# Tiles of x without columns of ones, and a chunk's columns 32 elements apart instead of 2

### What does this kernel compute?

```
def conv(X, weights, bias):            # 15 ways to map a matrix to a matrix:
    for i, blocks in enumerate(PARTITIONS):
        Y += einsum(...)               # X, its transpose, its diagonal, row sums, column sums,
    return Y + sum(bias)               # trace, total; each spread back and mixed by 16x16 weights

x = x + conv(_gn(x), L0_conv_weights, L0_conv_bias)
...                                    # L1, L2
x = x + conv(_gn(x), L3_conv_weights, L3_conv_bias)
```

### What does the change do?

The columns of ones are no longer part of x in HBM. Each slot's tile is 2048 elements of data followed by 32 ones, written once at the start by VectorE. In a tile the 32 positions of one column now lie side by side, so the 64 (or 65) columns of a chunk are 32 elements (128 B) apart; before they were 2 elements (8 B) apart. One DMA brings two runs of 8192 B per partition instead of one of 16512 B. The rows that are transposed are read 16 elements apart instead of side by side. VectorE's and GpSimd's patterns over a tile become plain, and GpSimd's copies, additions and masks that were in two instructions are one. `k_col` moves into `far_sum`.

```
-EIGHT = 2 * DATA + COLS
-EIGHTS = RANGE // SUB // 2
-TILE = EIGHTS * EIGHT
 HALF = RANGE // WROWS
+FULL = WIDE * HALF
+TILE = FULL + HALF
...
         def chunk(s, e, k, marked):
-            eight, odd = divmod(k // COLS, 2)
-            at = DATA if odd and marked else DATA + COLS if odd else 0
-            wide = WIDE + 1 if marked else WIDE
-            first = (2 * s + e) * TILE + eight * EIGHT + at
-            return early[:, first:first + wide * COLS].rearrange("p (i b) -> p i b", b=COLS)[:, :, k % COLS]
-        def four_rows(s, e, k):
-            first = (2 * s + e) * TILE + k // 2 * EIGHT + k % 2 * (DATA + COLS)
-            return early[:, first:first + DATA]
+            first = (2 * s + e) * TILE
+            return early[:, first:first + (TILE if marked else FULL)].rearrange("p (i k) -> p i k", k=HALF)[:, :, k % COLS * HALF // COLS + k // COLS]
+        def two_rows(s, e, k):
+            first = (2 * s + e) * TILE
+            return early[:, first:first + FULL].rearrange("p (i k) -> p i k", k=HALF // COLS)[:, :, k]
...
         def rows_of(s, e, lo=0, hi=BLK):
-            got = early[lo:hi, (2 * s + e) * TILE:]
-            return bass.AP(got.tensor, got.offset, [list(got.ap[0]), [COLS, WIDE], [EIGHT, EIGHTS],
-                                                    [DATA + COLS, 2], [1, COLS]])
+            first = (2 * s + e) * TILE
+            return early[lo:hi, first:first + FULL].rearrange("p (w k) -> p w k", k=HALF)
...
-                pair, to = bands[d // pairs_per_band][d % pairs_per_band], early[:, s * 2 * TILE:(s + 1) * 2 * TILE]
+                pair = bands[d // pairs_per_band][d % pairs_per_band]
+                to = early[:, s * 2 * TILE:(s + 1) * 2 * TILE].rearrange("p (e w) -> p e w", e=2)[:, :, 0:FULL]
                 if d < pairs - 1:
                     sp.dma_start(to, pair).then_inc(v_in[s], 16)
...
-                for e in range(2):
-                    last = nc.gpsimd.tensor_tensor(total[:, :, e], total[:, :, e], got[:, :, e, e:e + WIDE], ALU.add)
-                last.then_inc(gram_added, 1)
+                nc.gpsimd.tensor_tensor(gram_all, gram_all, got[:, :, 0:WIDE], ALU.add).then_inc(gram_added, 1)
...
-                for odd in range(2):
-                    last = nc.gpsimd.tensor_tensor(
-                        to[:, odd], got[:, :, :, odd],
-                        mask[:, :, odd].unsqueeze(1).to_broadcast([HALF, WIDE, EIGHTS, COLS]), ALU.mult)
-                last.then_inc(far_masked, 1)
+                nc.gpsimd.tensor_tensor(to, got, mask, ALU.mult).then_inc(far_masked, 1)
...
             nc.vector.memset(warm_zeros, 0.0).then_inc(warm_cleared, 1)
+            ones_of = early[:, :].rearrange("p (s w) -> p s w", w=TILE)[:, :, FULL:]
+            nc.vector.memset(ones_of, 1.0).then_inc(ones_built, 1)
...
-                nc.vector.tensor_reduce(part_sum[:, t % sums].rearrange("p h c -> p c h"), rows_of(s, e), AX.XYZ,
+                nc.vector.tensor_reduce(part_sum[:, t % sums].rearrange("p h c -> p c h"), rows_of(s, e), AX.X,
                                         ALU.add).then_inc(summed, 1)
```

More of the change, by code:

```diff
@@ L59 @@
 EPS = 1e-5
+ROW_AT = np.arange(HALF).reshape(HALF // COLS, COLS).T.reshape(-1)
 U_, V_, E_, B_, P_, Q_ = (slice(CH * k, CH * k + CH) for k in range(6))
@@ L108, in lay_out_band @@
     b[:, i, i] = 0.0
-    data = np.zeros((PARTS, tiles_per_range, BLK, EIGHTS, 2, PAIR, WROWS, COLS), np.float32)
+    data = np.zeros((PARTS, tiles_per_range, BLK, PAIR, WROWS, HALF), np.float32)
     row, p = np.arange(HALF)[:, None], np.arange(HALF)[None]
@@ L121, in lay_out_band @@
                     blk = np.roll(blk, HALF * g, axis=2)
[L122 to L127, removed]
+                    data[g, t, :, k * CH:(k + 1) * CH, h] = blk[:, ROW_AT].transpose(2, 0, 1)
+    pairs = data.reshape(-1, 2, BLK, FULL).transpose(0, 2, 1, 3)
+    return np.ascontiguousarray(pairs)
 def lay_out_strips(a, b):
@@ L268, in constants @@
         "v_own": (part[:, None] % WROWS == np.arange(WROWS)).astype(np.float64),
-        "far": (np.arange(HALF) > part[:, None] % HALF).astype(np.float64),
+        "far": (ROW_AT > part[:, None] % HALF).astype(np.float64),
         "kept_order": (part[:, None] == (part % DATA % (WROWS * COLS) * PAIR + part // (WROWS * COLS))[None]),
@@ L441, in build @@
         k_all = rs[0:1, :, :].rearrange("p r f -> p (r f)")[:, 0:BLK]
-        k_col = sb("k_col", [BLK, 1])
+        k_col = far_sum[:, 0, 0:1]
         ones = col_sum[0:1, :, :].rearrange("p b c -> p (b c)")
@@ L504, in build @@
         matrices_in, biases_in = sem("matrices_in"), sem("biases_in")
-        mean_cleared, warm_cleared = sem("mean_cleared"), sem("warm_cleared")
+        mean_cleared, warm_cleared, ones_built = sem("mean_cleared"), sem("warm_cleared"), sem("ones_built")
         dia_cleared, opposite_built, dia_built = sem("dia_cleared"), sem("opposite_built"), sem("dia_built")
@@ L538, in _ @@
                 else:
-                    sp.dma_start(to[:, 0:TILE], pair[:, 0:TILE]).then_inc(v_in[s], 16)
-                    sp.dma_start(to[:, TILE:], pair[:, TILE:]).then_inc(last_in, 16)
+                    sp.dma_start(to[:, 0], pair[:, 0]).then_inc(v_in[s], 16)
+                    sp.dma_start(to[:, 1], pair[:, 1]).then_inc(last_in, 16)
                 if d == PAIR_SLOTS - 1:
@@ L579, in add_octet @@
             def add_octet(q):
-                got = stage[:, q % 2].rearrange("p (m e) w -> p m e w", e=2)
-                total = gram_all.rearrange("p (m e) w -> p m e w", e=2)
+                got = stage[:, q % 2]
                 pool.wait_ge(gram_staged, q + 1)
-                rows = row_sum[:, q * REGIONS:(q + 1) * REGIONS].rearrange("p (m e) -> p m e", e=2)
-                for e in range(2):
-                    last = nc.gpsimd.tensor_copy(rows[:, :, e], got[:, :, e, 0 if e else WIDE])
-                last.then_inc(rows_added, 1)
+                nc.gpsimd.tensor_copy(row_sum[:, q * REGIONS:(q + 1) * REGIONS], got[:, :, WIDE]).then_inc(rows_added, 1)
                 if q == octets - 1:
@@ L611, in mask_far @@
                 got = rows_of(0, 0, lo, lo + HALF)
-                mask = c("far")[lo:lo + HALF].rearrange("p (e o b) -> p e o b", o=2, b=COLS)
-                to = far_rows[lo:lo + HALF].rearrange("p (o w e b) -> p o w e b", o=2, w=WIDE, b=COLS)
-                for odd in range(2):
-                    last = nc.gpsimd.tensor_tensor(
-                        to[:, odd], got[:, :, :, odd],
-                        mask[:, :, odd].unsqueeze(1).to_broadcast([HALF, WIDE, EIGHTS, COLS]), ALU.mult)
-                last.then_inc(far_masked, 1)
+                mask = c("far")[lo:lo + HALF].unsqueeze(1).to_broadcast([HALF, WIDE, HALF])
+                to = far_rows[lo:lo + HALF].rearrange("p (w k) -> p w k", k=HALF)
+                nc.gpsimd.tensor_tensor(to, got, mask, ALU.mult).then_inc(far_masked, 1)
             def add_far(r):
@@ L833, in _ @@
                         far_sum[lo:lo + HALF].rearrange("p h c -> p c h"),
-                        far_rows[lo:lo + HALF].rearrange("p (o w i) -> p w o i", o=2, w=WIDE), AX.XY,
+                        far_rows[lo:lo + HALF].rearrange("p (w k) -> p w k", k=HALF), AX.X,
                         ALU.add).then_inc(far_summed, 1)
@@ L867, in _ @@
             dve.wait_ge(gram_reduced, 1)
[L868 to L871, removed]
+            got = stage[:, (octets - 1) % 2]
+            link(nc.vector.tensor_reduce(gram_all[:, 0], got[:, :, 0:WIDE].rearrange("p m w -> p w m"), AX.X, ALU.add))
             link(tt(gram[:, :], gram[:, :], gram_all[:, 0], ALU.add))
@@ L947, in _ @@
             dve.wait_ge(rows_ready, 1)
-            link(nc.vector.tensor_copy(k_col[:, :], ps[:, 2, 64:65]))
-            nc.vector.tensor_scalar(row_term[:, :], ps[:, 3, 0:own_groups + KEPT_GROUPS], k_col[:, :], None, ALU.add).then_inc(row_term_done, 1)
+            link(nc.vector.tensor_copy(k_col, ps[:, 2, 64:65]))
+            nc.vector.tensor_scalar(row_term[:, :], ps[:, 3, 0:own_groups + KEPT_GROUPS], k_col, None, ALU.add).then_inc(row_term_done, 1)
             dve.wait_ge(row_term_done, 1)
@@ L1016, in turn @@
                         last = nc.tensor.transpose(turned_groups(q, b)[:, k],
-                                                   four_rows(t // 2 % PAIR_SLOTS, t % 2, 4 * b + k), ident)
+                                                   two_rows(t // 2 % PAIR_SLOTS, t % 2, 4 * b + k), ident)
                     last.then_inc(turned, 1)
@@ L1026, in _ @@
             pe.wait_ge(const_in, 16)
+            pe.wait_ge(ones_built, 1)
             for t in range(tiles):
```

### What does the profiler show before the change?

One profiled execution on the slowest core, in us unless ns is written; L12 is line 12 of the kernel. 1 busy time (PEld: TensorE's weight loads), 2 busy tenths in 40 slices (PEclk: granted clock), 3 DMA queues, 4 the chain that ended last, 5 costly groups with the idle time before them and its releaser, 6 DMA issues.

```text
span 1085.0 us, 37035 instructions; the slowest of 8 cores (1065.7 to 1085.0 us)
## 1 busy us (share of the span) xinstructions
PE 808.0 (74%) x17269; PEld 703.0 (65%) x17269; DVE 748.5 (69%) x457; ACT 70.5 (7%) x122; POOL 499.4 (46%) x912
## 2 busy tenths in 40 slices
PE   7977667777787776777767787666766667999991
PEld 5867666766777676776667776666666666644440
DVE  3668775787767877777777777677767683366771
ACT  2410000000000000000000000000000010100000
POOL 3475766774635465636554655365545552000000
PEclk8988999898979889888888898898888999999996
DMA  9978997999979989888888988898888899179998
GB/s 292 319 260 295 312 314 271 322 339 330 319 272 313 315 318 340 324 293 325 311 309 307 322 307 299 283 338 299 290 295 303 289 308 377 75 228 332 364 354 352
DMA packets 24298, 331.41 MB, mean 305 GB/s; under 512 B 2802, under 2 KB 3186, under 8 KB 4050
## 3 DMA queue, kind: packets, MB, share of 16 engines
q1 hardware_dynamic: 20736, 294.99, 78.5%
q10 hardware_dynamic: 3410, 34.07, 8.9%
HBM read 295.35 MB, written 33.70 MB: 303 GB/s over the span
## 4 chain that ended last, share of the span: by engine, by line
PE 73%; issue 23%; DMA 1%; DVE 1%; DVEq 0%; ACT 0%; SPq 0%
PE ps L1003 56%; PE ps L1193 10%; PE ps L1016 2%; DMA early<-band 1%; PE ps L1047 1%; PE ps L1068 1%; PE ps L1041 1%; DVE ring_own L962 0%; PE ps L1151 0%; PE ps L1072 0%; PE ps L1097 0%; PE ps L1131 0%; PE ps L1109 0%; DVEq L345 0%; ACT col L760 0%
## 5 line engine op out<-in xcount | busy, mean ns | idle before, releaser
L1003 PE MATMUL ps<-early 128*64 128x65 f32 x16384 | 612.0, 241 | 242.7 <-issue 242.6
L1003 PEld LDWEIGHTS ps<-early 128*64 128x64 f32 x16384 | 592.9, 155 | 263.4 <-issue 263.3
L823 DVE TENSOR_REDUCE ring_own<-early 128x64 f32<-128x2048 f32 x256 | 573.7, 2283 | 245.6 <-DMA early<-band 244.4
L673 POOL TENSOR_TENSOR col_sum<-col_sum,ring_own 64x64 f32<-64x64 f32 (+7 forms) x544 | 168.5, 310 | 310.9 <-DVE ring_own L823 278.0
L615 POOL TENSOR_TENSOR ring_own<-early,const 32x1024 f32<-32x1024 f32 x64 | 185.3, 2914 | 59.7 <-issue 42.3
L732 ACT ACTIVATE stage<-ps 128x1040 f32<-128x1040 f32 x32 | 33.3, 1040 | 785.2 <-PE ps L1003 785.2
L832 DVE TENSOR_REDUCE far_sum<-ring_own 32x64 f32<-32x2048 f32 x32 | 72.9, 2277 | 0.8
L602 POOL TENSOR_TENSOR shared<-shared,stage 128x512 f32<-128x512 f32 x62 | 72.2, 1186 | 0.0
L1193 PE MATMUL ps<-ring_own,mixer 128*128 128x512 f32 x96 | 41.6, 593 | 0.4 <-DVE ring_own L962 0.4
L962 DVE SCALAR_TENSOR_TENSOR ring_own<-ps,row_sum,stage 128x1024 f32<-128x1024 f32 x24 | 29.7, 1280 | 12.7 <-PE ps L1193 12.7
L1193 PE MATMUL ps<-early,mixer 128*128 128x512 f32 x80 | 35.0, 594 | 0.0
(11 more groups left out here) (166 smaller groups left out, 212.9 us busy)
## 6 DMA issues: line engine op xcount, KB each, us to landing
early<-band SPq DMA_DIRECT2D x127, 2064.0 KB, 10.4
strips_out<-ring_own ACTq DMA_DIRECT2D x9, 2048.0 KB, 25.9
ring_own<-strips_in SPq DMA_DIRECT2D x6, 2048.0 KB, 18.0
early<-strips_in SPq DMA_DIRECT2D x5, 2048.0 KB, 14.0
strips_out<-early ACTq DMA_DIRECT2D x4, 2048.0 KB, 30.0
strips_out<-ring_own ACTq DMA_DIRECT2D x4, 1024.0 KB, 16.6
early<-band SPq DMA_DIRECT2D x2, 1032.0 KB, 8.5
strips_out<-early ACTq DMA_DIRECT2D x4, 512.0 KB, 5.0
```

The lines of the kernel that those rows point to most:

```text
L673: last = nc.gpsimd.tensor_tensor(to, to, part_sum[lo:hi, t % sums, h:end], ALU.add)
L823: nc.vector.tensor_reduce(part_sum[:, t % sums].rearrange("p h c -> p c h"), rows_of(s, e), AX.XYZ, ALU.add).then_inc(summed, 1)
L1003: last = mm(regions(q)[lane:lane + WIDE, m // BANK_REGIONS, m % BANK_REGIONS], chunk(s, e, k, False), chunk(s, e, k, True), start=i == 0 a ...
```

### How long did it take before?

| what | value |
|---|---|
| time, median of 3 runs | 1090.5 us (1089.2 to 1096.4) |
| span of the profiled execution, slowest core | 1085.0 us |
| spans of the eight cores | 1065.7 to 1085.0 us |
| PE busy | 808.0 us (74%) |
| DVE busy | 748.5 us (69%) |
| POOL busy | 499.4 us (46%) |
| HBM read, written | 295.35 MB, 33.70 MB |
| DMA queue q1 (from SyncE): packets, MB | 20736, 294.99 |

### What was expected?

The prediction took TensorE, through instruction supply plus matmuls, to set the pace of the first 910 us. 1090.5 - 10 (shorter packets) + 1 (longer matmuls) gave about 1082 us, range 1035 to 1135 us.

### Faster or slower?

Slower: a run takes 15.8% more time than it did.

The changed kernel takes 1263.5 us (median of 4 runs, 1262.6 to 1263.9); the kernel before, measured beside it, 1092.9 us (1089.2 to 1096.4). The ratio is 1.158, with a 95% interval of 1.154 to 1.162: slower by 171 us, far above the range given.

What follows compares the result with a forecast made beforehand.

Steps and rivals of the forecast that it cites:

- the supply of instructions plus the matmuls: First 910 us: TensorE's pace taken as instruction supply plus matmuls, 612 + 243 us.
- the reading as a wait for instructions: TensorE's 0.30 to 3.08 us of "issue" between stretches of 128 matmuls, read as waiting for instructions over the same DMA engines.
- the matmul term: TensorE's products of x tiles: the 128 B step may lengthen matmuls, partly hidden under instruction supply; 0 to 2 us added.
- its rival: TensorE's operand reads take twice the time: 8.5 us per stretch, 218 us added, about 1308 us; slower by over 1%: 0.28.
- All cases slower by over 1%: Whole kernel: chance 0.28 for any time over 1% slower, against 0.40 for faster and 0.32 for within 1%.
- The 10 us to be gained: Transfers of x: shorter packets halve an instruction packet's wait behind one, 51 us in full; a fifth counted, 10 us.
- Work off the path: GpSimd and VectorE: simpler patterns shorten work that does not set the pace; counted as nothing.

### Why was the prediction wrong?

**The main cause.** The changed kernel is 171 us slower (1263.5 against 1092.9 us) because the weights and the moving operand of the Gram matrix's 16384 matmuls are read with a step of 128 B instead of 8 B. A matmul then takes TensorE 63.0 ns instead of 33 ns in an undisturbed stretch before (128 matmuls in 4.26 us). With the step of 8 B put back alone, everything else as changed, the kernel took 1094.6 us, and the kernel before 1107.1 us beside it.

**What bounds the kernel: right in kind, wrong as a sum.** The prediction said that TensorE sets the pace though VectorE waits for transfers, and that 128 matmuls (two tiles) cost about 6.8 us, of which only part is matmuls and the rest a gap that no semaphore explains. The runs bear this out. It also wrote the pace as the supply of instructions plus the matmuls; the runs show the longer of the two. With a step of 12 B the matmuls of two tiles took 6.13 us instead of 4.26 us, and the kernel took 1096.2 us beside 1098.1 us for the one before (one run each): the longer matmuls were taken out of the gaps.

**Why the gap: it ends when a packet of instructions has come.** These are counts of VectorE's reductions and of TensorE's matmuls begun up to a moment inside a gap (columns: the stretch and its length, busy us with the count, for TensorE also those of the weight loads, then TensorE's clock, DMA share, GB/s), first with a step of 12 B:

```profile
0.00:601.50 601.50, 376.45 (x168) 0.99 0.91 302
...
0.00:601.50 601.50, 504.86 (x10533) 491.18 (x10534) 0.99 0.91 302
```

then with the step of 8 B put back alone:

```profile
0.00:611.40 611.40, 381.02 (x170) 0.81 0.93 301
...
0.00:611.40 611.40, 409.13 (x10661) 395.74 (x10662) 0.81 0.93 301
```

10533 is 82 x 128 + 37, 10661 is 83 x 128 + 37, and the kernel before stood at 10277, 80 x 128 + 37. TensorE stops in mid-tile and three to four tiles behind VectorE, so it waits for no data. The place moves slowly through the span, from 39 to 16 matmuls after a multiple of 128 between 500 and 900 us, but it is the same in these kernels: of the 90 gaps of over 0.45 us that TensorE has with a step of 12 B before 905 us, 89 fall at a matmul at which the kernel before has one too. The DMA queue for instructions shows what comes there. The first line is from the page of the kernel before, the second from the stretch 582.2 to 582.4 us in its gap of 3.08 us:

```profile
q8 instruction: 134, 2.20, 0.8%
...
q8 instruction: 1, 0.02, 28.8%
```

Those 134 packets are 16 KB each, one for every 258 of TensorE's 2 x 17269 instructions, which is the 128 matmuls and 128 weight loads between two gaps. The one in the gap began at 582.3 us, and the matmuls went on at 584.7 us, 2.4 us later. Over the 115 gaps of the kernel before between 90 and 905 us the median of this distance is 2.3 us, and four in five lie between 2.2 and 2.6 us; with a step of 12 B it is 2.4 us as well. So the reading as a wait for instructions holds in the traces; no run changed the supply itself.

**The step that failed: the size of the matmul term.** The prediction said that the step of 128 B may lengthen the matmuls, that part of this hides under the supply of instructions, and that 0 to 2 us are left. It measured 178 us: the matmuls' busy time grew from 612.0 to 1031.6 us, and the gaps had only 242.7 us to give. The hiding was right in kind and ends at the pace of 6.7 us per two tiles ((612.0 + 242.7) / 128). The table shows, by the group's busy and idle time, what each step costs:

| step of weights, moving | 128 matmuls busy | busy and idle per two tiles | time, us | kernel before beside it, us |
|---|---|---|---|---|
| 8 B, 8 B (all else as changed) | 4.96 us | 6.76 us | 1094.6 | 1107.1 |
| 12 B, 12 B | 6.13 us | 6.75 us | 1096.2 | 1098.1 |
| 8 B, 128 B | 7.32 us | 7.33 us | 1172.4 | 1107.1 |
| 128 B, 8 B | 7.35 us | 7.37 us | 1173.5 | 1107.1 |
| 16 B, 16 B | 7.88 us | 7.89 us | 1242.1 | 1107.1 |
| 128 B, 128 B (the change) | 8.06 us | 8.07 us | 1263.5 | 1092.9 |

Up to about 6.7 us a longer matmul costs nothing; above it every nanosecond of a matmul counts 16384 times: (8.07 - 6.68) x 128 = 178 us. The prediction had this mechanism as its rival (operands 128 B apart take twice the time), with 8.5 us per 128 and 1308 us; 8.06 us and 1263 us were measured. All cases slower by over 1% together had a chance of 0.28, with no row behind the choice of a mild cost over a doubling: none of the rows it drew on has a matmul operand with a longer step. The range ended at 1135 us, so it did not cover a case that it had itself priced.

**What the step costs by.** Count the pieces of 16 B that an operand touches in a partition, here called lines. Of 64 elements, 32 lines of 16 B are touched with a step of 8 B, 48 with 12 B, and 64 with 16 B or 128 B. The measured stretches of 128 matmuls go the same way: 4.26, 6.13, 7.88 and 8.06 us. Per line that is 0.133, 0.128, 0.123 and 0.126 us, nearly one constant. A cost that grows with the step up to 16 B and then stays would give the same numbers, and no run tells the two apart; a cost of distance or of steps that are a power of two would not. With one operand at 8 B and the other at 128 B it was 7.3 us, so the operand with more lines sets most of the pace and the other adds to it only a little. With a step of 8 B it made no difference whether two neighbouring matmuls read the same lines or lines 4096 B apart (1089.4 us with the latter, 1098.1 us before). The Trainium skill, SBUF — State Buffer, section SBUF: two separate sides, states 16-byte lines and that two accesses per line are wanted for full rate. The traces agree: 33 ns with two elements per line, 61.5 ns with one. It also puts the free step at 4 float32 elements; here 4 elements cost 61.5 ns, and the measurement decides.

**The 10 us to be gained: about the right size, the reason open.** The prediction expected 10 us from shorter packets of x, because instruction packets would wait less behind them. With the step of 8 B put back, the rest of the change made the kernel 1.3% faster (ratio 0.987, interval 0.981 to 0.993), about 14 us. But the profiled executions don't show a faster supply: busy and idle time of the matmuls together were 864.8 us, against 854.7 us before, and 853.0 us in the variant that reads neighbouring matmuls 4096 B apart. These were taken at different granted clocks (0.81, 0.91 and 0.87 over the span), so they settle little. Shorter packets, 0.8% fewer bytes and lighter work on GpSimd (499.4 to about 452 us busy) were not told apart.

**Work off the path: not contradicted.** The prediction gave it nothing. GpSimd's busy time fell by 42 us, and VectorE's reduction stayed at 2283 ns; whether GpSimd has a part in the 14 us is open.

### What carries over to other kernels?

Price an operand's pattern by the 16-byte lines it touches: for these float32 matmuls (64 columns of weights, 65 moving) two elements per line ran at 33 ns, one at 61.5 to 63 ns, and with only one of the two operands spread out it was already 57 ns. Other shapes have to be measured: the transposes of 128 columns got a step of 64 B and took no longer (24.4 us busy before, 23.9 us after). Before calling a longer instruction hidden, compute the busy time per period at its worst plausible price and compare it with the period; if that exceeds it, the range has to hold that case. A simpler layout for the engines off the path is worth nothing if the engine that sets the pace pays for it.

### What did the runs show of the hardware?

- TensorE's stalls can sit at fixed places in its program and look in the profile like "issue" (with a step of 12 B 89 of 90 gaps fall where the kernel before has one). Here four in five ended 2.2 to 2.6 us after the start of a 16 KB packet on the DMA queue for instructions. They leave room for longer matmuls at no cost.
- The longer matmuls ran at a higher granted clock. These are the stretches from 320 to 520 us (PE busy, PEld busy, DVE, ACT, POOL, then clock, DMA share, GB/s) of the kernel before:

```profile
320.00:520.00 200.00, 140.88 (x3731) 135.54 (x3728) 144.55 (x66) 7.28 (x7) 100.57 (x173) 0.91 0.90 312
```

and with both operands at 12 B:

```profile
320.00:520.00 200.00, 183.20 (x3816) 177.96 (x3814) 146.72 (x66) 7.27 (x7) 91.11 (x157) 1.00 0.93 311
```

TensorE began about as many matmuls in both. At 12 B it was busy for 183 us of 200, and the clock was 1.00 (2.4 GHz); before it was busy for 141 us, and the mean was 0.91. Inside the kernel before, the stretches of 128 matmuls from 584.70 and 617.59 us, after 3.08 and 2.23 us of idle time, took 5.6 us at a granted clock of 0.70, partly at 1.2 GHz; those from 590.64 and 611.10 us, after 0.30 and 0.74 us, took 4.2 us at 1.00. With both operands at 12 B the stretches of 128 near 600 us took 6.12 to 6.15 us each. The slower reads thus cost less than their own length.
- A weight load's own record grows with the step (median 141 ns at 8 B before, 206 ns at 128 B after), also for the transposes (141 ns side by side, 196 ns with a step of 64 B); these took no more time, 23.9 us busy against 24.4 us before.
- VectorE's reduction of 2048 float32 elements takes 2283 ns whether it reads pairs of neighbours in 8-byte pieces or runs of 32 elements.
